# Token network with a gather of 512 rows per token tile: every tile written out, the first tiles in an order of their own

## The edit

The weights stream half by half: all 13 groups for the first eight tokens, then all 13 for the others (before, the halves alternated). The bias is added on the summed layout, and the first layer norm is done there too, four tokens at a time in both partition halves; the first half's falls into the stream of the second. PE turns the result, ACT spreads it to token tiles, and the copy through memory now serves only the later residuals. The first projection and the second norm are done for all tiles: tile 0 alone, tiles 1 to 7 together. POOL reads the indices from where DVE writes them, without a copy, and the waits on `got` and the nops go. Loops and register offsets go from all engines. Tiles 0 to 3 run in a written-out order of its own (`prologue`), in which tile 0's search is done in two halves of four heads; the steps after it have a new order as well. The last 16 slots of the last tile are worked off in pieces of 8, 4 and 4.

```diff
+GROUPS = ((0, 1), (1, 5), (5, TILES))
+SEARCHED = (0, 2, 1, 3)
+LAST = TILES - 1
...
+        PIECES = ((SLOTS - 2 * SP, SLOTS - SP), (SLOTS - SP, SLOTS - SP // 2), (SLOTS - SP // 2, SLOTS))
...
@@ block.sync
-                grp, half = n // 2, n % 2
+                half, grp = n // WG, n % WG
...
@@ block.gpsimd
-                pool.wait_ge(idx_ready, t + 1)
-                if started:
-                    for m in range(PARTS):
-                        pool.wait_ge(got[m], at(t - 2, 16 * SP, 16 * SP))
-                pool.tensor_copy(idx_now[:, n, :], idx_tile(t)).then_inc(idx_copied, 1)
-                pool.wait_ge(idx_copied, t + 1)
-                pool.nop(nofuse=True)
+            for t in range(TILES):
                 for c in range(CHUNKS):
+                    if c == 0:
+                        pool.wait_ge(idx_ready, t + 2 if t > 0 else 1)
+                    if t == 0 and c == CHUNKS // 2:
+                        pool.wait_ge(idx_ready, 2)
+                    if t > 0:
                         pool.wait_ge(up_done, at(t, PARTS, 2 * (c + 1) - PARTS))
-                        pool.nop(nofuse=True)
                     for s in range(CS * c, CS * (c + 1)):
+                        landed = got[0] if t == LAST and s >= SLOTS - SP // 2 else got[s // SP]
                         pool.indirect_dma_start(
                             out=rows_got[:, s, :], out_offset=None, in_=table,
-                            in_offset=bass.IndirectOffsetOnAxis(ap=idx_now[:, n, s:s + 1], axis=0)
-                        ).then_inc(got[s // SP], 16)
+                            in_offset=bass.IndirectOffsetOnAxis(ap=idx_all[:, t, s:s + 1], axis=0)
+                        ).then_inc(landed, 16)
...
@@ block.scalar
+            def move_half(f):
+                act.wait_ge(half_turned, f + 1)
+                for j in range(2):
+                    e = S // 2 * f + S // 4 * j
+                    src = bank(HALF_BANK[f]).rearrange("p (i j b) -> p i j b", i=S // 4, j=2)[:, :, j, :]
+                    dst = turned_h[:, :, :].rearrange("p t (a e) -> p e (t a)", e=S)[:, e:e + S // 4, :]
+                    nc.scalar.activation(dst, src, ACT.Copy).then_inc(half_moved, 1)
...
@@ block.vector
+            def norm_rows(src, dst, n, signal):
+
+                stats, mv, var, var2, rs, rs2 = (each[:, 0:n, :] for each in group_scratch)
+                line = group_line
+                for i in range(n):
+                    line.did(v.bn_stats(stats[:, i, :], src(i)))
+                line.settle(alone=True)
...
+                for i in range(n):
+                    last = v.tensor_scalar(dst(i), src(i), mv[:, i, 0:1], rs[:, i, :], ALU.subtract, ALU.mult)
+                last.then_inc(signal, 1)
...
+            def norm_half(f):
+
+                dve.wait_ge(h_copied, f + 1)
+                hold()
+                norm_rows(lambda i: h_cols[:, f, P * i:P * (i + 1)], lambda i: normed_h[f][:, i, :], S // 4, half_normed)
...
+                if n == WG + 2:
+                    add_half_bias(0)
+                    norm_half(0)
...
-            dve.wait_ge(h_loaded, 16)
-            v.tensor_tensor(h_tok[:, :, :], h_tok[:, :, :], bias_sb[:, :].unsqueeze(1).broadcast_to([P, TILES, P]),
-                            ALU.add).then_inc(biased, 1)
...
+            def prologue():
+
+                add_rows(0)
+                norm_group(0)
+                add_rows(1)
+                maxima(0, 0, 0)
+                maxima(0, 0, 1)
+                scale_keys(0, 0)
+                scale_queries(0, 0)
+                norm_group(1)
...
+                add_second(0)
+                norm_second(None, 0)
+                move_far(2, 0)
+                pick_near(2, 0)
+                move_outs(2, 0, 0)
+                substitute(2, 0, 0)
+                key_tops(0, 0)
+                key_tops(0, 1)
+                key_tops(0, 2)
+                pair_tops(0, 0, H // 2)
+                pair_numbers(0, 0, H // 2)
...
-            step(0, None, None, None, None)
-            step(1, 0, None, None, None)
-            step(2, 1, 0, None, None)
-            step(3, 2, 1, 0, None)
-            with dve.Fori(2, TILES - 2) as t:
-                step(t + 2, t + 1, t, t - 1, t - 2)
...
+            prologue()
+            for k in range(4, TILES + 4):
+                step(*[k - n if 0 <= k - n < TILES else None for n in range(5)])
+            for n in range(len(PIECES)):
+                last_dots(n)
+                last_cube(n)
+                last_gate(n)
+            last_finish()
```

More of the change, by code:

```diff
@@ L443, in diagonals, with last_gelu @@
                 last.then_inc(diag_ready, 1)
-            def step(f, m, t, c, d):
[L447 to L461, removed]
+            def last_gelu(n):
+                first, end = PIECES[n]
+                act.wait_ge(u_ready, at(LAST, CHUNKS, CHUNKS + n))
+                nc.scalar.activation(th[:, first:end], g3[:, first:end], ACT.Tanh,
+                                     scale=0.7978845608028654).then_inc(th_ready, 1)
@@ new lines, in last_diagonals @@
+            def last_diagonals(n):
+                first, end = PIECES[n]
+                act.wait_ge(val_ready, at(LAST, CHUNKS, CHUNKS + n))
+                if n < 2:
+                    act.wait_ge(up_done, at(LAST, PARTS, PARTS - 3 + n))
+                for s in range(first, end):
+                    last = nc.scalar.activation(diag[:, s // SP % 2, s % SP, :], ident, ACT.Copy, scale=val[:, s:s + 1])
+                last.then_inc(diag_ready, 1)
+            def prologue():
+                move_group(0)
+                beta(0, 0)
+                exps(0, 0, 0)
+                exps(0, 0, 1)
+                move_keys(0, 0)
+                move_scaled(0, 0)
+                move_queries(0, 0)
+                move_slabs(0, 0)
+                move_group(1)
+                beta(1, 0)
+                exps(1, 0, 0)
+                move_keys(1, 0)
+                move_first(0, 0, 0)
+                move_first(0, 0, 1)
+                exps(1, 0, 1)
+                move_last(0, 0, 0)
+                move_last(0, 0, 1)
+                move_out(0, 0)
+                move_scaled(1, 0)
+                move_slabs(1, 0)
+                move_norm(0, 2)
+                move_queries(1, 0)
+                relu(0)
+                move_norm(0, 3)
+                move_first(1, 0, 0)
+                move_first(1, 0, 1)
+                beta(0, 1)
+                exps(0, 1, 0)
+                move_last(1, 0, 0)
+                move_last(1, 0, 1)
+                exps(0, 1, 1)
+                move_out(1, 0)
+                move_keys(0, 1)
+                move_scaled(0, 1)
+                move_queries(0, 1)
+                move_slabs(0, 1)
+                move_norm(1, 2)
+                beta(2, 0)
+                relu(1)
+                exps(2, 0, 0)
+                move_first(0, 1, 0)
+                move_first(0, 1, 1)
+                exps(2, 0, 1)
+                move_last(0, 1, 0)
+                move_last(0, 1, 1)
+                move_keys(2, 0)
+                move_out(0, 1)
+                move_scaled(2, 0)
+                move_queries(2, 0)
+                move_norm(0, 4)
+                move_slabs(2, 0)
+                product_queries(0)
+                move_norm(1, 3)
+                beta(1, 1)
+                move_first(2, 0, 0)
+                exps(1, 1, 0)
+                move_first(2, 0, 1)
+                exps(1, 1, 1)
+                move_keys(1, 1)
+                move_scaled(1, 1)
+                move_queries(1, 1)
+                move_slabs(1, 1)
+                move_last(2, 0, 0)
+                move_last(2, 0, 1)
+                exps(3, 0, 0)
+                top_exp(0)
+                beta(3, 0)
+                move_out(2, 0)
+                move_group(2)
+                exps(3, 0, 1)
+                move_first(1, 1, 0)
+                move_first(1, 1, 1)
+                move_keys(3, 0)
+                move_queries(3, 0)
+                move_scaled(3, 0)
+                move_last(1, 1, 0)
+                move_norm(2, 2)
+                move_last(1, 1, 1)
+                move_out(1, 1)
+                gelu(0, 0)
+                relu(2)
+                move_slabs(3, 0)
+                move_norm(1, 4)
+                diagonals(0, 0)
+                product_queries(1)
+                move_norm(2, 3)
+                move_first(3, 0, 0)
+                diagonals(0, 1)
+                move_first(3, 0, 1)
+                beta(2, 1)
+                exps(2, 1, 0)
+                gelu(0, 1)
+                move_last(3, 0, 0)
+                exps(2, 1, 1)
+                move_last(3, 0, 1)
+                diagonals(0, 2)
+                move_scaled(2, 1)
+                move_out(3, 0)
+                move_keys(2, 1)
+                diagonals(0, 3)
+                move_slabs(2, 1)
+                gelu(0, 2)
+                move_queries(2, 1)
```

(227 more changed lines are left out.)

766 lines of the change are left out of this document (467 added, 299 removed).

## What the kernel has to compute

```python
h = einsum('bg,egp->bep', x, weight * mask) + bias          # 64 x 16 tokens of 128
# attention block on _layernorm(h)
out = einsum('bsi,hi->bsh', _layernorm(h), ip_w) + ip_b
out = fast_ff(out, ...first layer...)    # layer norm, q, k, v, beta, softmax of q and k,
                                         # delta rule over 16 steps, projection, residual
out = ffn(out, ...)                      # layer norm, 128 -> 512 -> 128, relu, residual
out = fast_ff(out, ...second layer...)
h = h + out
# product-key layer on _layernorm(h)
qh = (q_tok @ Wq.T + bq).reshape(-1, 8, 2, 64)
s, idx = top_k(einsum('nhcf,hcef->nhce', qh, keys), 8)       # 8 of 128, per head and half
best_s, best_pos = top_k(s[:, :, 0, :, None] + s[:, :, 1, None, :], 8)   # 8 of 64 pairs
indices = take_along_axis(128 * idx0 + idx1, best_pos)       # 64 rows of the table per token
x = gelu(einsum('nd,nhkd->nhk', q_tok, w_down[indices]))
h = h + einsum('nhk,nhkd->nd', x * softmax(best_s), w_up[indices])
```

## Baseline

| | before |
|---|---|
| time, median of 3 | 971.38 us (968.97 to 975.59) |
| profiled execution: time, span | 970.68 us, 968.8 us |
| busy share of the span: PE, DVE, ACT, POOL | 69%, 68%, 39%, 52% |
| mean granted TensorE clock | 0.813 |
| last masking of weights ends | 132.4 us |
| first gather starts | 292.24 us |
| last gather starts | 951.54 us |
| busy in 372 to 452 us (80 us): PE, DVE, ACT, POOL | 64.48, 66.71, 43.95, 60.56 us |
| largest stream of the DMA queues | 67.14 MB of gathered rows, 24576 packets |

### Profiler output for the unedited kernel

One profiled execution on the slowest core, in us unless ns is written; L12 is line 12 of the kernel. 1 busy time (PEld: TensorE's weight loads), 2 busy tenths in 40 slices (PEclk: granted clock), 3 DMA queues, 4 the chain that ended last, 5 costly groups with the idle time before them and its releaser, 6 DMA issues. The chain is left out here.

```text
span 968.8 us, 14285 instructions
## 1 busy us (share of the span) xinstructions
PE 667.4 (69%) x3864; PEld 511.7 (53%) x3864; DVE 655.1 (68%) x3059; ACT 377.9 (39%) x1443; POOL 500.8 (52%) x524
## 2 busy tenths in 40 slices
PE   3787736668878778679887768888875765653035
PEld 0111103646656667577686666767665655643035
DVE  3778853356797798788889769888974773652212
ACT  0000014054515437655473655647362371342124
POOL 0000000000007777777777777777777777777772
PEclk9989976579978879887898887989796786676576
DMA  9999952000003333333333333333333333333331
GB/s 339 373 372 373 377 164 89 1 1 1 1 1 88 106 102 102 106 104 101 104 104 101 100 103 105 97 104 103 104 98 106 107 98 105 108 100 103 106 106 44
DMA packets 55450, 118.86 MB, mean 123 GB/s; under 512 B 9040, under 2 KB 38104, under 8 KB 55000
## 3 DMA queue, kind: packets, MB, share of 16 engines
q0 software_dynamic: 24576, 67.14, 24.2%
q1 hardware_dynamic: 29976, 46.38, 13.8%
q10 hardware_dynamic: 832, 4.64, 1.2%
HBM read 117.07 MB, written 1.05 MB: 122 GB/s over the span
## 5 line engine op out<-in xcount | busy, mean ns | idle before, releaser
L319 POOL DMA_INDIRECT ring<-table,idx_now x512 | 498.6, 974 | 160.7 <-issue 151.1
L1198 PE MATMUL ps<-ring,mask_mem 128*128 128x128 f32 x1024 | 158.2, 321 | 81.7 <-ACT mask_mem L442 79.2
L1198 PEld LDWEIGHTS ps<-ring,mask_mem 128*128 128x128 f32 x1024 | 153.1, 236 | 91.2 <-ACT mask_mem L442 81.2
L812 DVE SCALAR_TENSOR_TENSOR mask_mem<-ring,q_now 128x128 f32<-128x128 f32 x512 | 114.8, 287 | 115.4 <-DMA ring<-table,idx_now 114.7
L442 ACT ACTIVATE mask_mem<-fc_sb,val 128x128 f32<-128x128 f32 x512 | 154.9, 406 | 29.6 <-DVE val L835 27.9
L311 POOL COPY idx_now<-idx_all 128x64 uint32 (+1 forms) x8 | 2.0, 250 | 290.7 <-DVE idx_all L785 290.6
L585 DVE TENSOR_TENSOR ring<-ring,mask_mem 128x1024 f32<-128x1024 f32 x78 | 90.9, 1220 | 25.2 <-DMA ring<-weight 25.2
L1038 PE MATMUL ps<-ring,x_mem 128*64 128x512 f32 x312 | 87.5, 658 | 26.0 <-DVE ring L585 23.6
L369 ACT ACTIVATE eqk<-ps,nmax 128x64 f32<-128x64 f32 x256 | 76.6, 340 | 25.4 <-DVE nmax L641 25.4
L1105 PEld LDWEIGHTS ps<-rhs_v,t8t 128*128 128x128 f32 x512 | 69.0, 212 | 26.0 <-issue 17.8
L1105 PE MATMUL ps<-rhs_v,t8t 128*128 128x64 f32 x512 | 71.2, 295 | 16.6 <-DVE t8t L715 9.8
(11 more groups left out here) (131 smaller groups left out, 1104.9 us busy)
## 6 DMA issues: line engine op xcount, KB each, us to landing
ring<-weight SPq DMA_DIRECT2D x26, 1536.0 KB, 12.2
ring<-table,idx_now POOLq DMA_INDIRECT x512
mats<-packed ACTq DMA_DIRECT2D x1, 2820.0 KB, 9.4
mask_mem<-mask SPq DMA_DIRECT2D x1, 2496.0 KB
x_mem<-x_t SPq DMA_DIRECT2D x1, 1248.0 KB
mats<-packed ACTq DMA_DIRECT2D x1, 845.0 KB, 7.4
fc_sb<-fconst ACTq DMA_DIRECT2D x1, 672.0 KB, 6.9
h_dram<-h_cols SPq DMA_DIRECT2D x2, 256.0 KB, 3.2
```

What stands on the lines that cost most here:

```text
L319: pool.indirect_dma_start(out=rows_got[:, s, :], out_offset=None, in_=table, in_offset=bass.IndirectOffsetOnAxis(ap=idx_now[:, n, s:s + 1] ...
L812: v.scalar_tensor_tensor(prod[:, k, :], rows_got[:, s, 0:P], 1.0, q_now[:, :], ALU.mult, ALU.mult, accum_out=xd[:, s:s + 1]).then_inc(dott ...
L1198: last = mm(bank(UP, 0, P), diag[:, m % 2, k, :], rows_got[:, s, P:2 * P], start=(s == 0), stop=(s == SLOTS - 1))
```

## Measured

Change in run time: -4.4%.

The changed kernel takes 927.68 us (median of 4 runs, 926.27 to 929.12); the kernel before, measured beside it, takes 971.07 us. The ratio is 0.9556, 95% interval 0.9526 to 0.9587: 43.4 us less.

What follows compares the result with a forecast made beforehand. POOL's unbroken gathering was taken to set the end: first gather at 258 us, row 652, tail 9, sum 919, plus 2 to 3 us outside the span, giving 922 us; 907 to 940 was to hold it 8 times in 10.

Steps and rivals of the forecast that it cites:

- the start of the first gather: When POOL begins gathering tile 0: claimed at about 258 us, 34 us earlier than before.
- the row of 512 gathers: POOL's gathers from first to last: 660 us before, claimed about 652 without the index copies and their waits.
- a tail: What follows the last gather: 16.3 us before, claimed about 9 with 4 slots left.
- the norms: Before tile 0's first projection: no memory trip with the bias, claimed gain 4 to 5 us; stream delay about 2.
- tile 0's way between the attention results: From tile 0's first attention result to its second: 70 us before, claimed about 50 with its own order, gaining 20.
- Search and numbers: Tile 0's key search and numbering before its first indices: claimed about 12 us when halved, gaining 6 to 7.
- the copies with their waits: POOL's index copies within the row: 7.2 us in eight waits and 2 of copying, claimed to go.
- a buffer freed late: Strongest way to the other side: new orders delay search or buffer, POOL pauses 7 us a tile, ending at 975 us.

## Looking back

### Why the prediction was right, and where it was off

**The mechanism.** The prediction took the time apart into the start of the first gather, the row of 512 gathers and a tail, because POOL issues one gather after the other and everything else keeps up. That holds, but for 3.9 us in which POOL waited for PE: the three differences, -30.5, -4.5 and -6.5 us, make up the 41.5 us by which the profiled span fell, and 922 us were forecast where 927.68 us were measured.

**The main cause.** The order of the first four tiles, with tile 0's search in two halves, brings the first gather 30.5 us earlier. With everything else as changed and only the first four tiles put back into the order of the kernel before, search in one piece, the first gather started at 292.6 us, as before the change (292.2), and the kernel took 957.39 instead of 927.68 us. In the old order tile 0 waited in its second layer behind the first layer of tile 1: the maxima of its second-layer keys came at 223.9 us before and come at 201.4 us now, and from the first attention result to the second it takes 53.9 us where it took 70.0. TensorE's clock is no rival there: over that stretch the mean granted clock was 0.84 of full speed, and 0.85 before. The Trainium skill, in "PSUM — Partial Sum Buffer", section "Engine vs sequencer instructions", calls the queues of ScalarE, VectorE and GpSimdE strict FIFO and says that matmuls start and complete in program order. By that rule the order in the program alone can hold tile 0 back, and the runs agree, with 30.8 us between the starts of two orders of the same work. Of these the halved search has 4.4 us, by the start with tile 0's search in one piece and all else as changed (266.1 us). The runs put back the order, not the norms: what the order would bring with the old norms was not measured.

**The first step that missed: the norms.** The prediction gave 4 to 5 us to the first norm on the summed layout, after some 2 us of delay in the weight stream. It gained 0.3 us: tile 0's first projection is read at 147.68 instead of 147.98 us. The way from the last masking to that projection did get shorter, about as counted, 10.0 us where it took 15.6, but the stream ends 5.2 us later (137.66 against 132.41 us), where some 2 were counted. DVE leaves the masking for 7.9 us, and the DMA queue waits up to 12.7 us for a slot of the ring. With the first half's bias and norm moved behind the stream the last masking ended at 134.1 us, the longest of those waits was 3.9 us, and the first gather still started at 261.9 us. So 3.5 us of the delay are that pause, which was counted as if the ring could nearly hide it. The other 1.7 us are lost between 42 and 57 us, where the masking waits 6.7 us for weights instead of 5.1, whether or not the norm stands in the stream.

**The second: tile 0's way between the attention results.** Put at 50 us, a gain of 20, it is 53.9 us, a gain of 16.1. Tile 1 still stands in it: between tile 0's two maxima of the second layer DVE waits 4.75 us for a product of tile 1. How much of the 3.9 us that is was not tried. The first attention block also became 4.4 us shorter, which the prediction did not count; that it makes up for the gain that the norms did not bring is luck. There the granted clock did differ: a mean of 0.82 of full speed where it was 0.62, between the two levels of 1.2 and 2.4 GHz (0.5 and 1), with PE busy for 29.8 of 38.1 us where it was 30.2 of 42.5. Order and clock are not separated in these 4.4 us. Search and numbers were put at about 12 us and took 12.3 (249.16 to 261.45). Together the start came out at 261.7 us where 258 were forecast.

**The third: the row.** 652 us were forecast, by taking off some 8 us for the copies with their waits. The row is 655.75 us. Taking out the copies was worth 5.8 us, because of each wait of 0.9 us the ordinary gap of 0.3 us stays and the first copy lies ahead of the row. The gathers also became 2.5 us shorter in all, which was not counted and made up for that mistake: luck again. What brought the miss is that POOL twice waited for PE to free the buffer, 3.9 us beyond the ordinary gap. The prediction had named a buffer freed late as a way to be wrong, at 7 us a tile; it came to 3.9 us in all. With the copy put back the row was 659.7 us, that excess was 0.8 us, and the kernel took 932.16 us. So the copies' cost was real; whether taking them out is what brought the wait on PE is not shown, as there was no such wait without the copy either when the first half's norm was moved behind the stream, or when the tail was in one piece. With tiles 0 to 3 too in the order of the new general step the row was 651 us without that wait, so the forecast number can be had when PE is not late.

**The tail.** Forecast at 9 us, it is 9.8. With the last 16 slots in one piece it was 15.3 us and the kernel took 934.59 us (927.93 to 937.42). What the split leaves is the landing: the last gather starts at 916.53 us and the first dot on it at 919.42. The Trainium skill, in "Perfetto Trace Analysis", section "DMA Instruction — SWDGE (GPSIMD)", says that the profile ends such an instruction when its descriptors are written, not when the data has moved. The trace agrees: the instruction takes 0.95 us, and the median to landing is 2.8 us.

**What stays open.** The halved search alone brings the first gather forward by 4.4 us (266.1 without it), but the time without it, 929.24 us with a ratio of 0.9500 to 0.9589, can't be told from that of the changed kernel. Of the 5.2 us by which the stream grew, 1.7 us remain when the norm is out of it; the place is known, the cause is not. When POOL waits for PE and when not, from one variant to the next, is open as well.

### What to carry to other kernels

When one engine works without a pause from its first item to the end, the time is its start plus its row plus a tail, and each of them can be worked on by itself: find the shortest way for the first item through all engines, and give the last item small pieces. The second item may pay for it only as far as it has time to spare: here that time fell from 9.2 us to 0.4. A fixed order that serves a full pipeline is not an order for filling it; write the first items out by themselves and see in the timeline behind whose work each stage of the first item stands. Work that is "hidden" in a stream still needs room in the stream's buffer: compare the length of the pause with what has landed in the slots, and not with the number of slots. Here four slots at 4.2 us each are 17 us of stream, and a pause of 7.9 us still cost 3.5: a load lands 12.2 us after its issue (median), so by an estimate from these figures about three of the four slots were still on their way.

### What the runs showed that was not expected

- The same work in another order moves the start by up to 63 us here: the first gather starts at 261.7 us in the written-out order, at 292.6 us in the old steps and at 324.6 us in the new steps, which serve the full pipeline well (row of 651 us). With the last of these the whole kernel is 2.3% slower than before, at 993.98 us.
- Normalising all tiles in groups takes two norm chains out of each of the first steps, and with the old order it did not bring tile 0 to the gathers earlier: its second attention result came at 261.74 us against 260.51 before.
- The memory trip of the sums, 9.8 us between the last masking and the bias (132.41 to 142.19 us), could be taken out of the path with a gain of 0.3 us at the first projection.
- The start of tile 0 is no longer all that counts. Before, tile 1's indices were written at 365.19 us, 9.2 us before POOL came to copy them (374.39). After the change they are written at 343.13 us, and POOL ends the last gather of tile 0 at 343.51. With the half norm behind the stream they came at 346.67 us, and POOL waited 3.3 us for them. By these figures a still earlier first gather would gain little here unless tile 1 came earlier too; no run tried that.
